# Expert down projection with the weights stationary: channels on partitions, gates spread through DRAM, GpSimd adding the experts

## The edit

W2 becomes the stationary operand of the down projection and the hidden chunk (512 columns) the moving one, so PD holds channels on partitions: one matmul per chunk in place of four. The transposed gates wT are stored to DRAM and loaded back to all 128 partitions as WS (8 x 512 floats in each). VectorE makes (PD + b2) * WS for an expert in one instruction of 512 columns into one of two buffers weighed, one slot later than the combine stood; GpSimd adds it to acc (the first to x1). The steps b2w, acc, turn and out are gone. Here W2's bias is a column eb2 of vec, eqt shares the buffer of eq, and the scratch size for dynamic DMA is set to 1024; those hunks of declaration and layout are left out.

```diff
@@ -76,9 +76,9 @@
 for _e, (_at, *_quarters) in enumerate(EXPERTS):
     for _c in range(FC):
         EXPERTS_STEPS += [(_at + _c // 2, "pe", f"up{FC * _e + _c}"), (_at + _c // 2, "act", f"gl{FC * _e + _c}")]
-    EXPERTS_STEPS += [(_at, "pe", f"dn{_e}q{_s}") for _s, _at in enumerate(_quarters)] + [(_quarters[-1], "dve", f"cb{_e}")]
-EXPERTS_STEPS += [(26, "pe", "wT"), (26, "act", "wTev"), (27, "pe", "b2w"), (27, "dve", "acc"), (56, "pe", "turn"),
-                  (56, "dve", "out")]
+    EXPERTS_STEPS += [(_at, "pe", f"dn{_e}c{_c}") for _c, _at in enumerate(_quarters)]
+    EXPERTS_STEPS += [(_quarters[-1] + 1, "dve", f"cb{_e}"), (_quarters[-1] + 1, "pool", f"ad{_e}")]
+EXPERTS_STEPS += [(26, "pe", "wT"), (26, "act", "wTev")]
 MOE = [step for step in EXPERTS_STEPS if step[0] < TILES]
 TAIL = [(step[0] - TILES, *step[1:]) for step in EXPERTS_STEPS if step[0] >= TILES]
 SLOTS = TILES
@@ -246,6 +246,9 @@
         lrc = sb("lrc", SUB)
         wts = sb("wts", HALVES, SUB, E)
         wT = sb("wT", T)
+        WS = sb("WS", E, T)
+        weighed = sb("weighed", 2, T)
+        gates = nc.dram_tensor("gates", (HALVES, E, T), F32, kind="Internal").ap()
         wdtx = sb("wdtx", P)
         wout = sb("wout", PAIRS, P)
         NM = 8
@@ -265,8 +268,9 @@
         setup_pe = sem("setup_pe")
         front = {e: Signal(sem(f"front_{e}"), events_of(FRONT, e)) for e in ("pe", "act", "dve", "pool")}
         post = {e: Signal(sem(f"post_{e}"), events_of(POST, e)) for e in ("pe", "act", "dve", "pool")}
-        moe = {e: Signal(sem(f"moe_{e}"), events_of(MOE, e)) for e in ("pe", "act", "dve")}
-        tail = {e: Signal(sem(f"tail_{e}"), events_of(TAIL, e)) for e in ("pe", "act", "dve")}
+        moe = {e: Signal(sem(f"moe_{e}"), events_of(MOE, e)) for e in ("pe", "act", "dve", "pool")}
+        tail = {e: Signal(sem(f"tail_{e}"), events_of(TAIL, e)) for e in ("pe", "act", "dve", "pool")}
+        gates_out, spread_in = sem("gates_out"), sem("gates_spread")
 
         def part(engine, event):
 
@@ -318,11 +322,20 @@
                 if up:
 
                     if up.follows(HALVES):
-                        sp.wait_ge(tail["dve"].sem, tail["dve"].at(up.n - HALVES, "out"))
+                        made = part("pool", "ad0")
+                        sp.wait_ge(made.sem, made.at(up.n - HALVES, "ad0"))
                     sp.dma_start(x1[:, up.half, :], image_half(x, up)).then_inc(xr_in[up.half], 16)
                 if ut:
-                    sp.wait_ge(tail["dve"].sem, tail["dve"].at(ut.n, "out"))
+                    sp.wait_ge(tail["pool"].sem, tail["pool"].at(ut.n, f"ad{E - 1}"))
                     sp.dma_start(image_half(out, ut), acc[:, ut.half, :]).then_inc(out_done[ut.half], 16)
+                if up:
+
+                    sp.wait_ge(moe["act"].sem, moe["act"].at(up.n, "wTev"))
+                    sp.dma_start(gates[up.half], wT[0:E, :]).then_inc(gates_out, 16)
+                    sp.wait_ge(gates_out, dma_count(up))
+                    if up.follows(1):
+                        sp.wait_ge(tail["dve"].sem, tail["dve"].at(up.n - 1, f"cb{E - 1}"))
+                    sp.dma_start(WS[:, :, :], gates[up.half].unsqueeze(0).to_broadcast([P, E, T])).then_inc(spread_in, 16)
 
             iterations(sp, run)
             for q in range(HALVES):
@@ -462,13 +475,6 @@
                     for s in range(SUB):
                         last = nc.tensor.transpose(PU[1][0:E, s * P:(s + 1) * P], wts[:, q, s, :], m("ident"))
                     last.then_inc(done.on(name), 1)
-                elif name == "b2w":
-
-                    pe.wait_ge(moe["act"].sem, moe["act"].at(n, "wTev"))
-                    for s in range(SUB):
-                        last = nc.tensor.matmul(PU[0][:, s * P:(s + 1) * P], wT[0:E, s * P:(s + 1) * P],
-                                                m("b2", rows=E), start=True, stop=True)
-                    last.then_inc(done.on(name), 1)
                 elif name[:2] == "up":
                     i = int(name[2:])
                     if i == 0 and un.static and n == 0:
@@ -476,9 +482,7 @@
                     if i == 0:
                         pe.wait_ge(post["pool"].sem, post["pool"].at(n, "tn"))
 
-                    if i == FC:
-                        pe.wait_ge(moe["dve"].sem, moe["dve"].at(n, "acc"))
-                    elif i == FC + 1:
+                    if i == FC + 1:
                         pe.wait_ge(moe["act"].sem, moe["act"].at(n, "wTev"))
                     elif i >= 2:
                         chunk = part("act", f"gl{i - 2}")
@@ -488,27 +492,20 @@
                     e, c = divmod(i, FC)
                     nc.tensor.matmul(PU[i % 2][:, :], W1[:, e, c * P:(c + 1) * P], tn[:, q, :], start=True, stop=True)\
                         .then_inc(done.on(name), 1)
-                elif name == "turn":
-                    pe.wait_ge(tail["dve"].sem, tail["dve"].at(n, f"cb{E - 1}"))
-                    for s in range(SUB):
-                        last = nc.tensor.transpose(PD[:, s * P:(s + 1) * P], acc[:, q, s * P:(s + 1) * P], m("ident"))
-                    last.then_inc(done.on(name), 1)
                 else:
 
-                    e, s = int(name[2]), int(name[4])
-                    if s == 0:
-                        hidden = part("act", f"gl{FC * e + FC - 1}")
-                        pe.wait_ge(hidden.sem, hidden.at(n, f"gl{FC * e + FC - 1}"))
-
+                    e, c = int(name[2]), int(name[4])
+                    hidden = part("act", f"gl{FC * e + c}")
+                    pe.wait_ge(hidden.sem, hidden.at(n, f"gl{FC * e + c}"))
+                    if c == 0:
                         if e:
                             summed = part("dve", f"cb{e - 1}")
                             pe.wait_ge(summed.sem, summed.at(n, f"cb{e - 1}"))
                         elif un.follows(1):
-                            pe.wait_ge(tail["dve"].sem, tail["dve"].at(un.n - 1, "out"))
-                    for c in range(FC):
-                        last = nc.tensor.matmul(PD[:, s * P:(s + 1) * P], hm[:, (FC * e + c) % NM, s * P:(s + 1) * P],
-                                                W2[:, FC * e + c, :], start=c == 0, stop=c == FC - 1)
-                    last.then_inc(done.on(name), 1)
+                            pe.wait_ge(tail["dve"].sem, tail["dve"].at(un.n - 1, f"cb{E - 1}"))
+                    nc.tensor.matmul(PD[:, :], W2[:, FC * e + c, :], hm[:, (FC * e + c) % NM, :], start=c == 0,
+                                     stop=c == FC - 1)\
+                        .then_inc(done.on(name), 1)
 
             def run(uf, us, up, ut):
                 for slot in range(SLOTS):
@@ -687,6 +684,8 @@
                 done = part("act", name)
                 if name == "wTev":
                     act.wait_ge(moe["pe"].sem, moe["pe"].at(n, "wT"))
+                    if un.follows(1):
+                        act.wait_ge(gates_out, dma_count(un, 0))
                     nc.scalar.copy(wT[0:E, :], PU[1][0:E, :])\
                         .then_inc(done.on(name), 1)
                 else:
@@ -694,11 +693,12 @@
                     made = part("pe", f"up{i}")
                     act.wait_ge(made.sem, made.at(n, f"up{i}"))
 
+                    e, c = divmod(i - NM, FC)
                     if i >= NM:
-                        used = part("pe", f"dn{(i - NM) // FC}q{SUB - 1}")
-                        act.wait_ge(used.sem, used.at(n, f"dn{(i - NM) // FC}q{SUB - 1}"))
+                        used = part("pe", f"dn{e}c{c}")
+                        act.wait_ge(used.sem, used.at(n, f"dn{e}c{c}"))
                     elif un.follows(1):
-                        act.wait_ge(tail["pe"].sem, tail["pe"].at(un.n - 1, f"dn{(i - NM) // FC + E}q{SUB - 1}"))
+                        act.wait_ge(tail["pe"].sem, tail["pe"].at(un.n - 1, f"dn{e + E}c{c}"))
                     nc.scalar.activation(hm[:, i % NM, :], PU[i % 2][:, :], ACT.Gelu, bias=v("eb1", i))\
                         .then_inc(done.on(name), 1)
 
@@ -790,8 +790,24 @@
                     nc.gpsimd.tensor_tensor(tn[:, q, :], yc[:, :], psq[:, :], ALU.mult)\
                         .then_inc(done.on(name), 1)
 
+            def moe_step(name, un):
+                n, q, e = un.n, un.half, int(name[2:])
+                made = part("dve", f"cb{e}")
+                pool.wait_ge(made.sem, made.at(n, f"cb{e}"))
+                if e:
+                    before = part("pool", f"ad{e - 1}")
+                    pool.wait_ge(before.sem, before.at(n, f"ad{e - 1}"))
+                elif un.follows(HALVES):
+                    pool.wait_ge(out_done[q], 16 * un.image)
+                nc.gpsimd.tensor_tensor(acc[:, q, :], acc[:, q, :] if e else x1[:, q, :], weighed[:, e % 2, :], ALU.add)\
+                    .then_inc(part("pool", name).on(name), 1)
+
             def run(uf, us, up, ut):
                 for slot in range(SLOTS):
+                    for table, un in ((TAIL, ut), (MOE, up)):
+                        if un:
```

(48 more changed lines are left out.)

## The program it belongs to

```python
t = _to_tokens(x)                      # 4 x 1024 tokens of 128 channels, after x = x + conv/mamba block
# _ln_t(t) -> xf
gate_logits = xf @ Wg + bg
top_w, top_i = jax.lax.top_k(gate_logits, 2)
top_w = jax.nn.softmax(top_w, axis=-1)
w_dense = jnp.sum(jax.nn.one_hot(top_i, E, dtype=xf.dtype) * top_w[..., None], axis=1)
out = jnp.zeros_like(xf)
for e in range(E):                     # E = 8, hidden width 512
    h = jax.nn.gelu(xf @ W1[e] + b1[e], approximate=False)
    out = out + w_dense[:, e:e + 1] * (h @ W2[e] + b2[e])
t = t + out
```

## The kernel as it stood

| what | value |
|---|---|
| time, median of 3 runs | 1227.18 us (1226.14 to 1227.62) |
| span of the profiled execution | 1222.9 us |
| busy, whole span | TensorE 973.5 us (80%), VectorE 998.0 us (82%), ScalarE 640.2 us (52%), GpSimd 530.0 us (43%) |
| busy in 633 to 767 us | TensorE 113.06 us, VectorE 121.52 us, ScalarE 72.13 us, GpSimd 62.69 us; granted clock 0.91 |
| busy in 1125 to 1223 us | TensorE 84.70 us, VectorE 20.30 us, ScalarE 45.97 us, GpSimd 3.58 us; granted clock 1.00 |
| chain that ended last, by engine | TensorE 42%, VectorE 35%, issue 13%, ScalarE 5%, GpSimd 3% |
| copy of the gated bias to acc, and last add with x1 (VectorE) | 0.692 us and 0.681 us each |
| add of dt (VectorE, reads SBUF twice, 128x512) | 1.367 us each |
| store of 256 KB of the result | 2.0 us from issue to landing |

### Profiler output for the unedited kernel

How to read it: one execution, slowest core, us unless ns; L and a number is a source line. 1 busy time by engine, 2 the same in 40 slices (tenths; PEclk the granted TensorE clock), 3 DMA queues, 4 the chain that set the end, 5 groups by cost and what they waited for, 6 DMA issues and landing times.

```text
span 1222.9 us, 13251 instructions
## 1 busy us (share of the span) xinstructions
PE 973.5 (80%) x3654; PEld 524.8 (43%) x3654; DVE 998.0 (82%) x1556; ACT 640.2 (52%) x854; POOL 530.0 (43%) x332
## 2 busy tenths in 40 slices
PE   3464557788887888978987788878987899889897
PEld 1121122244444544544544444544444455555665
DVE  2599999999899988999899879998899978961211
ACT  4654534454755554554655455554755565445454
POOL 0174755554525462544435453544435464540100
PEclk9999995679998898989998989988999899899999
DMA  5000000000000000000000000000000000000000
GB/s 230 0 18 0 1 0 17 0 1 1 1 1 18 9 1 1 1 27 1 1 1 26 3 1 1 1 27 1 1 1 18 1 1 1 18 1 1 10 1 9
DMA packets 4251, 13.67 MB, mean 11 GB/s; under 512 B 592, under 2 KB 592, under 8 KB 3664
## 3 DMA queue, kind: packets, MB, share of 16 engines
q1 hardware_dynamic: 4176, 12.79, 2.9%
HBM read 10.69 MB, written 2.10 MB: 10 GB/s over the span
## 4 chain that ended last, share of the span: by engine, by line
PE 42%; DVE 35%; issue 13%; ACT 5%; POOL 3%; DVEq 1%; DMA 1%; ACTq 0%; SPq 0%; POOLq 0%
PE PD L509 14%; DVE h L940 14%; PE PU L489 10%; DVE bx L925 5%; PE PR L398 4%; DVE acc L1062 3%; PE G L431 3%; DVE conv L857 3%; DVE g L953 2%; PE G L425 2%; PE G L409 2%; PE G L369 2%; ACT a L632 2%; DVE BC L876 1%; DVE dt L897 1%
## 5 line engine op out<-in xcount | busy, mean ns | idle before, releaser
L761 POOL TENSOR_TENSOR yacc<-yacc,g 128x512 f32<-128x512 f32 x240 | 382.9, 1595 | 415.9 <-DVE g L953 413.4
L398 PE MATMUL PR<-BC,sel 64*128 64x512 f32 x512 | 215.8, 577 | 171.7 <-DVE bx L925 164.4
L702 ACT ACTIVATE hm<-PU,vec 128x512 f32<-128x512 f32 x256 | 174.8, 687 | 227.2 <-PE PU L489 224.4
L509 PE MATMUL PD<-W,hm 128*128 128x128 f32 x2048 | 276.9, 292 | 20.4 <-DVE acc L1062 14.5
L509 PEld LDWEIGHTS PD<-W,hm 128*128 128x128 f32 x2048 | 259.4, 204 | 77.2 <-issue 62.9
L489 PE MATMUL PU<-tn,W 128*128 128x512 f32 x512 | 260.4, 635 | 16.8 <-ACT hm L702 16.8
L398 PEld LDWEIGHTS PR<-BC,sel 64*128 64x128 f32 x512 | 82.2, 212 | 359.4 <-DVE bx L925 213.1
L925 DVE TENSOR_TENSOR bx<-u,PR 128x512 f32<-128x512 f32 x256 | 169.7, 663 | 37.5 <-PE PR L398 37.0
L632 ACT ACTIVATE a<-dt,vec,negA 128x512 f32<-128x512 f32 x256 | 189.4, 802 | 7.0 <-DVE h L940 6.6
L940 DVE TENSOR_TENSOR_SCAN h<-a,carry,bx 128x512 f32<-128x512 f32 x128 | 189.0, 1476 | 0.2
L940 DVE TENSOR_TENSOR_SCAN h<-a,bx 128x512 f32<-128x512 f32 x128 | 184.1, 1439 | 0.4
(11 more groups left out here) (117 smaller groups left out, 796.7 us busy)
## 6 DMA issues: line engine op xcount, KB each, us to landing
W<-in_w SPq DMA_DIRECT2D x2, 2048.0 KB, 14.3
X<-in_x SPq DMA_DIRECT2D x8, 256.0 KB, 3.1
x<-in_x SPq DMA_DIRECT2D x8, 256.0 KB, 3.4
out<-acc SPq DMA_DIRECT2D x8, 256.0 KB, 2.0
mat<-in_mats SPq DMA_DIRECT2D x1, 1188.0 KB, 5.3
a<-in_sels SPq DMA_DIRECT2D x1, 1024.0 KB, 7.3
vec<-in_vecs SPq DMA_DIRECT2D x1, 39.0 KB, 1.8
```

The lines of the kernel that those rows point to most:

```text
L398: nc.tensor.matmul(PR[row_bank(which, i)][:, :], sel[rows, state, :], BC[rows, un.half, pair, :], start=True, stop=True)\
L509: last = nc.tensor.matmul(PD[:, s * P:(s + 1) * P], hm[:, (FC * e + c) % NM, s * P:(s + 1) * P], W2[:, FC * e + c, :], start=c == 0, stop= ...
L702: nc.scalar.activation(hm[:, i % NM, :], PU[i % 2][:, :], ACT.Gelu, bias=v("eb1", i))\
L761: ins = nc.gpsimd.tensor_tensor(yacc[:, pair, :], yacc[:, pair, :], g[:, i % NH, :], ALU.add)
```

## Measured

The kernel now needs 2.0% more time.

The kernel after the change takes 1250.69 us (median of 4 runs, 1247.43 to 1253.97) against 1226.82 us before: ratio 1.0197, 95% interval 1.0176 to 1.0219. It is slower by 2.0%, where 1213 us was forecast.

A forecast was written before the change was run, and what follows sets the result against it. VectorE and TensorE were taken to share the limit. About 10 us gained over 7 half images after costs and 5 us at the drained end were summed to -14 us: 1213 us, range 1188 to 1243.

The forecast's parts named there:

- VectorE and TensorE share the limit, and a saving counts in part: Per half image: VectorE loses 6.9 us, TensorE 2 to 4 plus about 1.7; after costs 1 to 2 us gained.
- The late combines cost 1.2 us each: Down projections of experts 4 and 6 wait for a combine one slot later, costing 1.2 us each.
- GpSimd costs 3 us of waits through its order and 2.5 us by slowing VectorE: Per half image, 8 GpSimd adds of 1.5 us delay squares and normalisations, and slow VectorE operations reading SBUF twice.
- The spread of the gates just fits: Gates' 2 MB trip out and back, about 2 us then 7 to 9, fits the 11 to 12 us before the first combine.
- The strongest way that was named to a slower time: Gates' copy takes 5 us longer, stalling VectorE then TensorE in eight half images; with GpSimd waits 1245 us; slower 0.28.
- The drained end gains 5 us: At the drained end, 15 experts gain about 0.4 us each in pitch and waits: 5 us.

## Afterwards

### Why the prediction was wrong

The measured cause of the slower kernel is twofold. **The combines of experts 3 and 5 were moved one slot later, into the slot where TensorE wants to start the next down projection: putting these two back took the changed kernel from 1250.7 to 1221.4 us. GpSimd's additions make VectorE's own instructions longer: cutting seven of eight to 4 columns took it to 1221.5 us. Both together gave 1195.1 us, 2.5% faster than the kernel before.** The kernels with short additions leave most of the sum over the experts out, so they measure a cost and are no faster version. The changed kernel has a gain of some 31 us in it and pays about 56 us.

The forecast had both costs in its sum. What failed is first the size of the gain, which was put at more than twice what came through, and then the price of the late combines, which was put at half.

1. *VectorE and TensorE share the limit, and a saving counts in part.* Right in kind, but this is the term that missed most. The forecast reckoned 6.9 us for VectorE and about 4 to 6 us for TensorE in a half image and let roughly 9 us of them come through before costs. With both costs removed a steady half image took 132.99 us against 136.85 us: 3.9 us came through. Both savings were sized too high. On VectorE the old combines were counted as 32 times 0.340 us, 10.9 us, but four of them overlap and took 1.11 us together: they were busy 71.7 us in the span, 9.0 us for each of eight half images. The new ones took 0.745 us and not 0.675 us. So VectorE's saving was 4.4 us. On TensorE an old half down projection that began behind a row for the scan (1.98 us in the chain) was set against four long matmuls that ran straight on behind it (1.73 us). The undisturbed half projections of the timeline took 1.95 or 2.05 us before and 1.88 or 1.98 us after, by what stands ahead of them. That is 0.07 us each, 1.1 us for 16, where 2 to 4 us were put down.

2. *The late combines cost 1.2 us each.* This is the second step that failed. The forecast reckoned only with the down projection's time less the scan that covers it. Putting the two combines back took a steady half image from 142.05 to 137.38 us, 2.3 us for each combine. What was missing is, by the timeline, the clock. In the late order TensorE stood idle for 3.20 us and then ran the half projection at a granted clock of 0.50 in 3.78 us; with the combine back it waited 0.82 us, the clock was 1.00 and the same work took 1.98 us. The two late combines alone, put into the kernel before, made it 44 us slower (1270.0 us). No run changed the clock alone; its share is read from these rows.

3. *GpSimd costs 3 us of waits through its order and 2.5 us by slowing VectorE.* The sum of 5.5 us was nearly right (5.1 us with the additions cut short), by luck, as the split was not. Moving the additions behind everything else in GpSimd's slot left the time at 1251.6 us, so the order costs nothing that can be told. The slowing is the cost: with the combines in their old place, short additions made the span 26.6 us shorter and VectorE's busy time 28.2 us, while its idle time stayed. The Trainium skill's page "GPSIMD Engine Reference", section "Key points", says that GpSimd shares its SBUF interfaces with VectorE and contends with instructions that are in a 2-port performance mode or have two SBUF inputs. The traces agree on two inputs: the sum of dt took 1.127 us with the long additions and 0.805 us without (1.243 us in the kernel before, beside GpSimd's older work), while the product that reads one operand from PSUM took 0.676 us in both.

4. *The spread of the gates just fits.* Right: the combine of the first expert waited for it once, 9.5 us at the drained end, where TensorE then stood idle for 2.53 us. The store took 1.45 us and the load to all partitions 6.9 us. The forecast had 7 to 9 us; the rate of the constants' load that it named (1188 KB in 5.3 us) gives 9.1 us for 2 MB, so the lower end had no row. The strongest way that was named to a slower time, a copy 5 us too long, did not happen. The time it gave, 1245 us, is near the measured one only because of other costs.

5. *The drained end gains 5 us.* Right: 5.7 us, from 140.3 to 134.6 us. Two experts took 16.12 us there before and 15.47 us after, 0.33 us less for each expert, where 0.4 us was put down for each of 15. The gain came although the chain of waits now runs through the gates' way to DRAM and back:

```profile
1181.93 1.45 DMA gates<-wT
1183.38 0.02 issue
1183.40 6.69 DMA WS<-gates
...
1190.17 0.76 DVE weighed L1068
```

The sum thus was 4.7 us of late combines for 2.4 us, 5.1 us of GpSimd for 5.5 us and 3.9 us of gain for some 9 us, in each steady half image: plus 5.2 us (the two costs overlap a little), where the forecast had minus 1 to 2 us.

One more cost hides in the 3.9 us. Three kinds of VectorE instructions became longer than before, by 15.3 us over the span, and stayed so with short additions: the product u, the comparison of the gate logits (0.552 to 1.307 us) and the step th of the front (0.532 to 0.755 us). The groups of u before and after:

```profile
L902 DVE TENSOR_TENSOR u<-dt,xs 128x512 f32<-128x512 f32 x16 | 18.7, 1167 | 0.5
L918 DVE TENSOR_TENSOR u<-dt,xs 128x512 f32<-128x512 f32 x16 | 24.3, 1522 | 0.6
```

In both traces u took 0.69 us where no GpSimd instruction ran beside it and 1.64 us where one did. Before, 8 of 16 had one beside them, and after, 14 of 16. So these instructions moved in time onto GpSimd's older work. Which part of the change moved them is open; no run separated that.

### What to carry to other kernels

In a kernel whose order is fixed by tables, look at each moved step for the consumer that stands in the same slot: a PSUM bank that came free at the end of the slot left TensorE waiting for 2 to 3.3 us here, and one slot for two of eight combines was worth 29 to 44 us. When many small instructions go, take what they cost from their busy time and not from count times mean, as they may overlap. Compare the times of two kinds of work only where the same kind of work stands ahead of both. Work moved to GpSimd is not free because GpSimd is idle: count what VectorE reads from SBUF twice while it runs, and measure it by VectorE's busy time in a run with the additions cut short. When a change bundles a reordering with a new formulation, price both apart; here the kernel without the two costs, which also leaves out most of the sum, was 2.5% faster than before.

### What the runs showed of the hardware

A tiny VectorE instruction can be held as long as a big one. The product of the gates, 32 columns and two SBUF operands, took 0.184 us in the mean with short additions and 0.963 us with long ones. In the timeline of the changed kernel it takes 1.19 us beside the additions of the scan's running sum (yacc), which stand behind an expert addition on GpSimd. So part of the slowing falls beside GpSimd's older work, which the new additions push to a later time. The reverse shows too, GpSimd's addition of 2.12 us beside a scan, where the last one of the kernel, alone, took 1.26 us:

```profile
679.61 1.21 DVE L956 TENSOR_TENSOR_SCAN h<-a,bx 128x512 f32<-128x512 f32 x1
679.78 2.12 POOL L802 TENSOR_TENSOR acc<-acc,weighed 128x512 f32<-128x512 f32 x1 [5.41 <-DVE weighed L1068]
...
681.85 2.62 POOL L761 TENSOR_TENSOR yacc<-yacc,g 128x512 f32<-128x512 f32 x2
681.98 1.19 DVE L1010 TENSOR_TENSOR le<-le,chosen 128x32 f32<-128x32 f32 x1
```

Not only reads of two tiles are held. The step th, which reads one SBUF tile of 512 columns, took 0.41 to 0.43 us alone and 1.04 to 1.14 us beside a GpSimd instruction in the changed kernel. The scan took 1.21 to 1.23 us (1.27 to 1.28 us with a carry) in all 72 cases without a GpSimd instruction beside it, and up to 2.36 us with one.

And a copy of 16 KB from DRAM to all 128 partitions, 2 MB written, landed in 6.9 us, while the two loads of 2 MB of weights at the start took 14.5 us in the median, with other loads in flight beside them.
